# Two steps per loop iteration in place of four in a 32-step scan on one core

**Trace summary.** One profiled execution on the slowest core, in us unless ns is written; L12 is line 12 of the kernel. 1 busy time (PEld: TensorE's weight loads), 2 busy tenths in 40 slices (PEclk: granted clock), 3 DMA queues, 4 the chain that ended last, 5 costly groups with the idle time before them and its releaser, 6 DMA issues.

```text
span 758.1 us, 26805 instructions
## 1 busy us (share of the span) xinstructions
PE 576.1 (76%) x10531; PEld 454.4 (60%) x10532; DVE 315.7 (42%) x841; ACT 232.1 (31%) x794; POOL 206.6 (27%) x323
## 2 busy tenths in 40 slices
PE   2656657566665759768979867629999999999993
PEld 2545546455554648758969757515666666666662
DVE  2434444343544438775858572461222222222220
ACT  1323333232332346353644542201211111222220
POOL 2223233233323315340523400011222222222221
PEclk9567565785756569889998998659999999999997
DMA  8200000000000040000000040522445571111112
GB/s 328 77 5 3 5 4 4 5 3 5 5 3 5 4 148 0 3 1 3 1 3 0 0 146 0 174 97 77 147 151 158 149 250 25 28 28 28 28 21 70
DMA packets 21375, 41.57 MB, mean 55 GB/s; under 512 B 1936, under 2 KB 15376, under 8 KB 20880
## 3 DMA queue, kind: packets, MB, share of 16 engines
q1 hardware_dynamic: 16816, 33.92, 12.6%
q0 software_dynamic: 4464, 6.16, 4.7%
HBM read 34.83 MB, written 6.29 MB: 54 GB/s over the span
## 4 chain that ended last, share of the span: by engine, by line
PE 60%; issue 19%; DVE 9%; ACT 5%; POOL 3%; DMA 1%; POOLq 1%; DVEq 0%; SPq 0%; ACTq 0%
PE bank L1298 19%; PE bank L1318 9%; PE bank L1066 7%; PE bank L1197 6%; PE bank L1049 6%; PE bank L1054 4%; PE bank L1120 3%; ACT work L536 2%; PE bank L1307 2%; DVE split_inputs L846 2%; POOL work L472 2%; DVE work L812 1%; DVE work L807 1%; PE bank L1182 1%; ACT split_inputs L602 1%
## 5 line engine op out<-in xcount | busy, mean ns | idle before, releaser
L1298 PE MATMUL bank<-work 128*128 x368 | 147.5, 544 | 2.1 <-ACT work L676 1.2
L1066 PE MATMUL bank<-work 128*32 128x32 f32 x4096 | 85.4, 229 | 51.3 <-issue 50.0
L1049 PE MATMUL bank<-work 128*32 128x64 f32 x2048 | 80.0, 283 | 44.3 <-issue 28.3
L1066 PEld LDWEIGHTS bank<-work 128*32 128x32 f32 x4096 | 68.2, 140 | 63.1 <-issue 55.5
L1298 PEld LDWEIGHTS bank<-work 128*128 128x128 f32 x368 | 67.9, 192 | 57.2 <-issue 55.6
L536 ACT ACTIVATE work<-bank 128x64 f32<-128x64 f32 x320 | 50.9, 224 | 166.7 <-PE bank L1054 166.7
L1049 PEld LDWEIGHTS bank<-work 128*32 128x32 f32 x2048 | 52.7, 143 | 53.6 <-issue 31.2
L472 POOL TENSOR_TENSOR work<-work 128x512 f32<-128x512 f32 x40 | 53.1, 1332 | 102.9 <-DVE work L812 102.9
L511 POOL DMA_INDIRECT sum<-work,target_i x23 | 36.4, 1584 | 164.1 <-DVE work L1009 160.9
L1318 PE MATMUL bank<-work 128*128 x322 | 73.4, 380 | 0.5 <-ACT work L686 0.5
L1120 PE MATMUL bank<-split_inputs,split_weights 128*128 128x256 f32 x480 | 66.9, 303 | 4.4 <-DVE split_inputs L802 3.5
(11 more groups left out here) (155 smaller groups left out, 719.9 us busy)
## 6 DMA issues: line engine op xcount, KB each, us to landing
work<-w SPq DMA_DIRECT2D x24, 896.0 KB, 6.6
work<-wqkv SPq DMA_DIRECT2D x1, 2688.0 KB, 13.8
work<-wo SPq DMA_DIRECT2D x1, 1792.0 KB, 19.0
drive<-drive_in SPq DMA_DIRECT2D x1, 1024.0 KB, 6.6
normed_rows<-trace SPq DMA_DIRECT2D x1, 1024.0 KB, 10.6
trace<-x_tok SPq DMA_DIRECT2D x1, 1024.0 KB, 5.2
sum<-drive SPq DMA_DIRECT2D x1, 1024.0 KB, 4.8
work<-coefs SPq DMA_DIRECT2D x1, 448.5 KB, 4.3
```

Of the source, the lines that this page charges most:

```text
L1049: mm(bank[k % 2][j * B:(j + 1) * B, 0:W], scale_of[scale][:, j * B:(j + 1) * B], x, start=start, stop=False, skip_group_check=True)
L1066: mm(bank[k % 2][j * B:(j + 1) * B, to * B:(to + 1) * B], coupling_sb[:, c, at_col:at_col + B], tanh_sb[:, c * B:(c + 1) * B], start=False ...
L1298: last = mm(bank[2 * h + m][:, 0:FH], rows_t[:, c, :], weights(turn, (m * DC + c) * FF + h * FH, FH), start=(c == 0), stop=(c == DC - 1))
```

**Timings so far.**

- time before, median of 3 runs: 757.88 us (755.71 to 760.01)
- the profiled execution: its own time: 759.97 us
- its span, with mean granted TensorE clock: 758.1 us, 0.826
- from 12 to 279 us, about the scan: PE, DVE, ACT, POOL busy: 169.31, 115.47, 90.94, 84.73 us, clock 0.66

**Reference program.**

```python
def _derivative(q, p, drive, coupling, bias):
    i_couple = jnp.tanh(q) @ coupling.T
    dq = q - q ** 3 / 3.0 - p + drive + i_couple + bias
    dp = EPSILON * (q + ALPHA - BETA * p)
    return dq, dp

def scan_fn(carry, drive):          # 32 times, one after the other
    # dq1, dp1 ... dq4, dp4: the derivative at q, p and at three points made from the one before
    q = clip(q + DT / 6.0 * (dq1 + 2 * dq2 + 2 * dq3 + dq4), -CLAMP, CLAMP)
    p = clip(p + DT / 6.0 * (dp1 + 2 * dp2 + 2 * dp3 + dp4), -CLAMP, CLAMP)
    return (q, p), q

h = rmsnorm(trace, ln_w)            # then q, k, v, rope, causal attention, wo, residual
ht = rmsnorm(x, ff_ln_w)            # then top-2 gates and, for each expert e:
ye = silu(ht @ w1[e]) * (ht @ w3[e]) @ w2[e]
out = out + we[:, None] * ye
```

**Modification.**

`STEPS`, the number of steps written out in each iteration, goes from 4 to 2 for all four engines, so the loops make 16 iterations. The first piece of the raw weights stays 4/32 under a name of its own. ScalarE's loop becomes two loops with the same body, of 2 and of 14 iterations; its waits on the raw weights move out of the body, ahead of the first and between the two.

```diff
-STEPS = 4
+STEPS = 2
+FIRST = 4
...
-            for signal, lo, hi in ((in_first, 0, STEPS), (in_attn, STEPS, T)):
+            for signal, lo, hi in ((in_first, 0, FIRST), (in_attn, FIRST, T)):
...
-            with act.Fori(0, T // STEPS) as r:
-                for t, last_step in ((r * STEPS + k, k == STEPS - 1) for k in range(STEPS)):
+            def steps(r):
+                for t in (r * STEPS + k for k in range(STEPS)):
...
-                        if k == 1:
-                            act.wait_ge(in_first, 16 * N_ATTN)
-                            if last_step:
-                                act.wait_ge(in_attn, 16 * N_ATTN)
...
+            act.wait_ge(in_first, 16 * N_ATTN)
+            with act.Fori(0, FIRST // STEPS) as r:
+                steps(r)
+            act.wait_ge(in_attn, 16 * N_ATTN)
+            with act.Fori(FIRST // STEPS, T // STEPS) as r:
+                steps(r)
```

**Outcome.** Faster: a run takes 10.7% less time than it did.

The changed kernel takes 677.40 us (median of 4 runs, 674.78 to 681.84); before, with one more run beside it, 758.94 us (755.71 to 761.26). The ratio is 0.8934, with a 95% interval of 0.8872 to 0.8997: about 81 us less. The profiled execution spans 677.0 us at a granted TensorE clock of 0.933.

What follows compares the result with a forecast made beforehand. The round of TensorE, ScalarE and VectorE bounds the scan, with TensorE often waiting for its own code instead. A scan of 183 us against 266 us saves 83 us: 757.9 - 83 gives 675 us, range 655 to 706 us.

Steps and rivals of the forecast that it cites:

- Reading "issue" as waits for code: TensorE's weight loads in the scan: 92.5 us on "issue" are waits for its own instructions, the loop's code fetched again every iteration.
- the prediction's 576: Matrix products in TensorE's attention loop body, which seems to be kept, against 912 in a scan iteration, which is not.
- The sum: Scan: 32 steps of 5.4 us, 173 us, with first fetches and jumps 183 us against 266 us; 83 us saved.
- the jump term: TensorE's scan loop with two steps: sixteen jumps back may cost 3 us in all.
- the other side: TensorE's two-step body does not stay: eight more jumps back at 2.8 us each, about 780 us; slower by over 0.5%: 0.07.

**Why the prediction was right.**

**The main cause.** TensorE's loop of four steps, 912 matrix products as the trace counts them, did not stay in the engine and was brought in anew in each of the 8 iterations; the loop of two steps, 456 products, stays. From about 20 us to the scan's end the instruction packets, which bring the code, fell from 68 to 3, the waits of TensorE's weight loads on its own instructions from 92.5 us to 5.6 us, and the scan ended 82.2 us earlier. With two steps in TensorE's loop alone the kernel took 680.57 us against 761.45 (ratio 0.8948, 0.8917 to 0.8979); with two steps in every other loop it did not move (ratio 0.9998, 0.9975 to 1.0021).

**Reading "issue" as waits for code** held. The prediction took it from two places: nine instruction packets in one iteration of the scan, and only two in the second pass of the attention loop, whose body is shorter. That body has 564 products in the trace; the prediction's 576 counted a window of 44 us, slightly longer than the pass. That the length decides was tested apart from the steps and jumps: with four steps and half of the coupling left out, 656 products in the body, no packet came from 47 to 110 us, and four in all from 20 to 195 us. So the limit lies between 656 and 912 products; no run narrowed it further.

**What the Trainium skill states of it.** The Trainium skill, page "Runtime: NRT & Kernel Launch", section "Instruction fetch mechanics", states that TensorE's instruction memory holds 128 KiB, or 2048 instructions, refilled in blocks of 16 KiB. The trace agrees on the block: packets are 16.4 KB (1.41 MB / 86). On the size the runs agree only in part. By the 123 to 124 products that the trace has between two waits, 656 products are 5.3 packets, and they stayed; 912 products are 7.4 packets, and they did not. By the two figures of the Trainium skill eight blocks would fit, an estimate; why 7.4 did not stay is not shown. The same section of the Trainium skill states that a taken jump to a target outside a window of two pages forces a fetch; for TensorE the measurement differs, as the loop of 656 products jumped back without one.

**The sum** had 32 steps of 5.4 us, 7 us for the first pass and 3 us for sixteen jumps, 183 us in all, against 266 us before; a scan shorter by 83 us. The 7 us and the 3 us were estimates that no row stood behind. From the first product to the last square sums the scan took 261.5 us before (11.95 to 273.48) and takes 179.3 us after (11.97 to 191.25), so both sides were about 4 us too high, and it was luck that these errors cancelled in the 82.2 us. Before, the 33.2 us of the iteration that was read were taken for all eight, whose mean is 32.7 us. After, the steps take 5.35 and 5.40 us in turn, 32 of them about 172 us, which leaves 7.1 us: 5.7 us in the first pass, where two waits for code take 5.6, and the rest mostly behind the last step. A jump costs at most 0.05 us, under 1 us in all, so the jump term was the one most too high, by over 2 us.

**What the waits hid, and the clock.** The prediction put the gain below the waits because some of them hide waits for other engines. That was right, but it was one of two terms: 86.9 us of waits for code went (92.5 - 5.6) and 82.2 us came back, and the terms between are larger than their difference. The weight loads' waits for the other engines, in the groups that the profile lists, grew from 20.1 to 53.1 us over the scan without its first wait. Against this TensorE's busy time (the first figure behind the length of the stretch) fell by 26 us for the same 7300 products, at a granted clock of 0.97 in place of 0.67; before, and then after:

```profile
12.00:274.00 262.00, 166.34 (x7300) 137.45 (x7300) 112.75 (x480) 87.89 (x513) 84.73 (x224) 0.67 0.07 25
```

```profile
12.00:191.50 179.50, 140.28 (x7300) 106.04 (x7300) 110.79 (x479) 87.58 (x513) 84.96 (x224) 0.97 0.06 26
```

The clock needed no term of its own in the sum, because the step that the prediction read was one at full clock (1.00 in that stretch).

**The price of the other side.** The prediction put a jump to code that is not there at 2.8 us over an ordinary wait, which gave 780 us. The trace before has seven waits at jumps back, 3.55 to 4.25 us each, 2.4 to 3.1 us over the ordinary 1.2. But with TensorE's 32 steps written out, without the seven jumps, the kernel took 709.24 us, a ratio of 0.9304 (0.9258 to 0.9349), or 53 us less: 7.6 us for each jump. Code that ran in order also came faster, a packet every 3.65 us on average in place of 4.1 (two packets took 7.21 us in place of 8.10 where the granted clock was 1.00 in both); whether the jumps slow that code too is not shown. If they do, the price was too low. No run has a loop of two steps that does not stay, so the 780 us were not tested, and this did not touch the forecast, since the loop stayed.

**What to carry to other kernels.**

When the waits of an engine on "issue" come at regular distances inside a loop, set the instruction packets of one iteration beside those of another loop's second pass: a body that brings packets in every pass is too long, and a shorter body, even with twice the jumps, can be worth more than writing the loop out (here 680.57 us with two steps in TensorE's loop, 709.24 with all 32 written out). Shorten the loop of the engine that waits on "issue"; the shorter loops of the others gave nothing here. Price a round at the granted clock of a stretch in which the engine is not held up.

**What was not expected of the hardware.**

Written out in full, the scan still waits for code: packets came one every 3.65 us on average, and never in less than 3.46, while TensorE in the kept loop runs through as much code in 2.9 us (5.38 us a step of 228 products, 123.5 products a packet).

Fewer products made the scan slower: with half of the coupling left out, the granted clock over the scan was 0.68 in place of 0.97. In some stretches it was half (the lower level, 1.2 GHz), and there a step took 5.72 us; at full clock (2.4 GHz) the same kernel needed 5.36 us for a step, and the changed kernel, with all products, 5.38. TensorE was waiting for code in neither kernel then; it had fewer products between its waits for the other engines, 164 in a step in place of 228. That this is what lowered the clock is not shown. That kernel's scan ended at 198.2 us, 4.4 us later than the changed kernel's, though it computes less and waited less for code in its first pass (3.9 us against 5.6).
